# A two-layer decoder on one core: routing logits spread over two bodies, the choice of experts from shifted logits, and two small state-space steps one unit later

## The chip, the cores and the metric

The kernel runs on one core of a Trainium2 chip. The metric is the device time of one execution in microseconds (us), from three runs of the kernel before on the chip. Engines are named as in the profile: PE is TensorE, with PEld its weight loads, DVE is VectorE, ACT is ScalarE, POOL is GpSimd, SP is SyncE, which here only issues transfers.

## What is computed

The batch is 32 sequences of 128 tokens with 128 features. Six stages follow each other, each added to its input and normalised:

```
x = _layernorm(x + _L0_attn_ref(x, ...))        # stage 0, causal attention, 16 heads
x = _layernorm(x + _L0_xattn_ref(x, ctx, ...))  # stage 1, cross attention over 77 keys, with a temperature
x = _layernorm(x + _L0_ffn_ref(x, ...))         # stage 2, two of 8 linear experts
x = _layernorm(x + _L1_attn_ref(x, ...))        # stage 3, state space (Mamba), 16 states, 256 channels
x = _layernorm(x + _L1_xattn_ref(ctx, x, ...))  # stage 4, cross attention over 77 keys
x = _layernorm(x + _L1_ffn_ref(x, ...))         # stage 5, two of 8 gated experts and a shared one
```

Both expert stages choose two experts for each token from a softmax over 8 logits. At equal values the lower index comes first. The shape of it in stage 2:

```
logits = x @ router_w.T
probs = softmax(logits)
topk_vals, topk_idx = top_k(probs, 2)
```

In the state space a recurrence runs over the tokens of each sequence, for 256 channels by 16 states: `h = dA_t * h + dBu_t`, `y = sum over n of h * c_t`, where the factor of B and C come from a projection of `x`.

## The kernel before

Every engine has its own instruction stream, written out by hand, and semaphores between them. Each stage is a block: the next stage starts on any engine when all engines have reached the end of the block and the last store of the stage has landed (`all_stored` on SP). Sequences are worked on in groups of four, so a stage has eight groups (`NG`).

**Cross attention (stages 1 and 4).** A loop over bodies k, each with four steps j, holds work of several groups at different ages. For a sequence, PE does scores, then (`TURN` steps later) sixteen transposes of the probabilities in four parts (`turn`), one step later 16 small products with the values (`times_v`) and the output projection (`project_out`). POOL multiplies the probabilities by the inverse sums (`normalise`), ACT takes exponentials and copies each part out of PSUM, DVE takes maxima and sums. When four sequences are projected, DVE adds the residual (`resid`) and finds mean and variance, POOL the inverse root (`rstd`), ACT (stage 1) or DVE (stage 4) writes the normalised rows `ys`, SP stores them, PE turns them (`tail_pe`) and ACT copies them into `xT_all`. The last body is `LAST`, which is 10 in stage 1 and 9 in stage 4. In the last two bodies no new sequence enters: stage 1 turns its last four sequences at the steps (9, 1) to (9, 3) and (10, 0) and projects the last one at (10, 1), stage 4 turns its last at (8, 2) and projects the last at (8, 3).

**Routing.** The logits of a sequence are one product of 128 by 128 with 8 columns, which the hardware does in two passes, each with a weight load. Those of the first 28 sequences (`c.early`) are made within the cross attention before, by `early_logits`, in the last body, ahead of the last `tail_pe`. The last four follow in the next stage (`Routing.logits`). Then `Routing.choose` on DVE makes from the logits the maximum, the shifted logits, then waits for ACT's exponential, makes the sum, its inverse and the probabilities, and picks the best and the second best (`pick`, five instructions each). All work on 128 by 256 elements. Nearly every instruction is followed by an explicit `drain()` of DVE. Stage 2 then makes weights from it, stage 5 splits them into bf16 parts; PE, ACT and POOL have little else to do until that is done.

**State space (stage 3).** A group has 16 units k. For a unit PE broadcasts two states' B into PSUM (`broadcast_b`), DVE multiplies them (`drive_unit`) and scans (`scan_unit`), POOL multiplies by C (`read_unit`), PE sums (`sum_state`), ACT makes the decays (`decays`, two units ahead). Around the units every engine does the front of the next group h (`front_step(h, k)`) and the tail of the group before (`tail_step`). At k = 11 of the front PE projects B and C, ACT copies them out as bf16 and as f32 (`high`, `bc`), and a chain of small parts splits them: `rest` (DVE, k = 11), `mid` (ACT, k = 12), `rest2` (DVE, k = 13) and three copies into `parts` (ACT, k = 15). `broadcast_b(h, 0)`, which PE issues at k = 15, waits for `parts`. At k = 14 DVE makes `delta` of the next group between `drive_unit` and `scan_unit`, after the last unit `du`. The queue of each engine keeps the written order:

```
for k in range(U):
    drive_unit(g, k)
    if k == 14 and h is not None:
        make_delta(h, True)
    scan_unit(g, k)
    if tail is not None:
        tail_step(tail, k)
    if h is not None:
        front_step(h, k, True)
```

`gated_output` (tail, k = 1) needs the sums of the former group's last two units. At k = 6 the tail's residual needs `project_out`, which PE issues at k = 5. In the first four steps PE also has the convolutions of the next front.

Of the kernel before, what the change touches and what calls it, by code (L numbers as in the profile page):

```python
# [16 lines left out]
ALU = mybir.AluOpType  # L17
# [447 lines left out]
def cross_attention(c, nc, stage):  # L465
# [21 lines left out]
    BIASED, RESIDUAL, NORM, TAIL = ((2, 3), (3, 2), (3, 3), (3, 3)) if tempered else ((1, 2), (2, 0), (2, 1), (2, 3))  # L487
    sem, bank = c.sem, c.bank
# [113 lines left out]
    with nc.Block() as block:  # L602
# [119 lines left out]
        def _(pe):  # L722
# [94 lines left out]
            def early_logits():  # L817

                pe.wait_ge(shift_done, B + 1)
                pe.wait_ge(c.yT_copied, n0 + NG)  # L820
                for b in range(c.early):
                    pe.matmul(c.bank(0)[:, b * E:(b + 1) * E], c.xT_all[:, b * P:(b + 1) * P], c.router[:, :],
                              start=True, stop=True)

            def body(at):
# [6 lines left out]
                for j in range(G):  # L832
                    turns, values = there(at.k, j, TURN), there(at.k, j, TURN + 1)
                    if there(at.k, j):
                        scores(at, j)
                    if turns:
                        turn(at, j, 0)
                        turn(at, j, 1)
                    if values:
                        times_v(at, j)  # L840
                    if turns:
                        turn(at, j, 2)
                    for name in at.sides(j)[:1]:
                        side(name)
                    if turns:
                        turn(at, j, 3)
                    for name in at.sides(j)[1:]:
                        side(name)
                    if values:
                        project_out(at, j)  # L850
                    if (n := at.tail(j, TAIL)) is not None and not c.last:
                        pe.wait_ge(outT_copied, at.at(j, TURN + 1) + 2 if values else B + 1)
                        if not values:
                            pe.wait_ge(c.yT_copied, n + 1)
                        if at.k == LAST:
                            early_logits()
                        tail_pe(c, pe, n, pv_bank)

# [221 lines left out]
class Routing:  # L1080
# [23 lines left out]
    def choose(self, dve):  # L1104
# [8 lines left out]
        def pick(values, out):  # L1113

            dve.tensor_reduce(best[:, :], values[:, :, :], X, ALU.max)
            dve.drain()
            dve.tensor_tensor(key[:, :, :], values[:, :, :], spread(best), ALU.is_equal)
            dve.drain()
            dve.tensor_tensor(key[:, :, :], key[:, :, :], order, ALU.mult)
            dve.drain()  # L1120
# [4 lines left out]

        dve.wait_ge(self.logits_done, 1)
        dve.tensor_reduce(best[:, :], logits, X, ALU.max)
        dve.drain()
        dve.tensor_tensor(self.shifted[:, :, :], logits, spread(best), ALU.subtract).then_inc(self.shift_done, 1)
# [3 lines left out]
        dve.reciprocal(self.inverse[:, :], self.total[:, :])  # L1133
        dve.drain()
        dve.tensor_tensor(probs[:, :, :], probs[:, :, :], spread(self.inverse), ALU.mult)
        dve.drain()
        pick(probs, chosen)
        dve.scalar_tensor_tensor(left[:, :, :], chosen[:, :, :], -2.0, probs[:, :, :], ALU.mult, ALU.add)
        dve.drain()
        pick(left, self.w)  # L1140
        dve.tensor_tensor(chosen[:, :, :], chosen[:, :, :], self.w[:, :, :], ALU.add)
        dve.drain()
        dve.tensor_tensor(self.w[:, :, :], probs[:, :, :], chosen[:, :, :], ALU.mult)
# [426 lines left out]
def mamba(c, nc, stage):  # L1570
# [71 lines left out]
    with nc.Block() as block:  # L1642
# [180 lines left out]
        def _(act):  # L1823
# [4 lines left out]
            def front_step(h, k, former):  # L1828
# [39 lines left out]
                if k == 12:  # L1868
# [57 lines left out]
        def _(dve):  # L1926
            def front_step(h, k, former):
                if k == 11:
                    dve.wait_ge(bc_copied, h + 1)
                    dve.tensor_tensor(rest[:, :], late_bank[0:3 * BC, :], high[:, :], ALU.subtract).then_inc(rest_done, 1)  # L1930
                if k == 13:
# [286 lines left out]
```

## Time and profile before

| what | value |
|---|---|
| three runs of the kernel before | 2134.3, 2136.42, 2147.48 us (median 2136.42) |
| the profiled execution's own time | 2142.32 us |
| its span | 2140.5 us, 32798 instructions |
| PE busy | 1723.1 us, 80% |
| DVE busy | 1475.7 us, 69% |
| ACT busy | 1136.3 us, 53% |
| POOL busy | 1003.0 us, 47% |
| mean granted TensorE clock | 0.899 |

The shares are means over six stages with different limits. The page draws them in 40 slices of some 53.5 us: digits are tenths, PEclk is the granted clock.

```profile
PE   6999999988467877775688988889658997888886
DVE  3655656556699895444399999999958996455565
PEclk9999999999668775887799999999888997899999
```

Stage 1 lies in slices 10 to 17 (501 to 892 us), stage 2 in 892 to 1018, stage 3 in 1018 to 1591, stage 4 in 1591 to 1808, stage 5 after it.

### The profile page before, as it was taken

How to read it: one execution, taken by the hardware profiler on the slowest of the kernel's cores; microseconds unless marked ns; L12 is line 12 of the kernel's file. 1: busy time of each engine (PE TensorE's matmuls, PEld its weight loads, DVE VectorE, ACT ScalarE, POOL GpSimd, SP SyncE). 2: the span in 40 equal slices, each digit the busy share in tenths (PEclk: the TensorE clock that was granted, in tenths of full speed). 3: DMA queues.
4: the chain of work that ended last, by engine and by line, in shares of the span. 5: the costliest groups of instructions: out<-in, count | busy, mean ns of one | idle time of the engine just before them, and what ended most of it. 6: DMA issues, size and time to landing. Idle time of an engine off the chain costs nothing. (4 is left out here: it accounts for less than half of the span.)

```text
span 2140.5 us, 32798 instructions
## 1 busy us (share of the span) xinstructions
PE 1723.1 (80%) x10715; PEld 1042.8 (49%) x10810; DVE 1475.7 (69%) x2175; ACT 1136.3 (53%) x1945; POOL 1003.0 (47%) x838
## 2 busy tenths in 40 slices
PE   6999999988467877775688988889658997888886
PEld 5777777776245555532233333334225666333332
DVE  3655656556699895444399999999958996455565
ACT  3555555555388787455465656556415773333332
POOL 1222222222267666344277677777755764123232
PEclk9999999999668775887799999999888997899999
DMA  4000000000000000000111012210210100000000
GB/s 137 11 11 15 15 10 15 10 10 11 14 7 9 16 6 11 11 15 24 80 62 71 36 79 84 84 64 24 84 44 17 36 23 16 0 6 9 5 10 10
DMA packets 30950, 64.32 MB, mean 30 GB/s; under 512 B 5319, under 2 KB 18068, under 8 KB 26644
## 3 DMA queue, kind: packets, MB, share of 16 engines
q1 hardware_dynamic: 30868, 63.26, 8.1%
q8 instruction: 47, 0.77, 0.1%
q14 instruction: 35, 0.29, 0.0%
HBM read 48.30 MB, written 2.36 MB: 24 GB/s over the span
## 5 line engine op out<-in xcount | busy, mean ns | idle before, releaser
L1691 POOL TENSOR_TENSOR m_state<-m_state,m_c_wide 128x512 f32<-128x512 f32 x256 | 335.9, 1334 | 143.9 <-DVE m_state L1958 143.9
L235 POOL TENSOR_TENSOR probs<-probs,row_inv 128x512 f32<-128x512 f32 x128 | 130.5, 1041 | 387.1 <-DVE row_inv L443 387.1
L1958 DVE TENSOR_TENSOR_SCAN m_state<-m_decay,psum 128x1024 f32<-128x1024 f32 x128 | 292.6, 2286 | 10.8
L1773 PE MATMUL psum<-m_state,w_ident 128*128 128x512 f32 x512 | 260.0, 632 | 2.1 <-POOL m_state L1691 2.0
L1886 ACT ACTIVATE m_decay<-m_delta,m_minus_a 128x508 f32<-128x508 f32 x256 | 167.8, 710 | 135.8 <-DVE m_state L1958 81.3
L432 DVE TENSOR_REDUCE row_max<-psum 128x4 f32<-128x512 f32 x128 | 87.9, 686 | 201.2 <-PE psum L281 201.1
L669 POOL TENSOR_TENSOR s_probs<-s_probs,s_row_inv 128x1232 f32<-128x1232 f32 x64 | 143.9, 2248 | 110.0 <-DVE s_row_inv L1025 109.9
L787 PE MATMUL psum<-w_ident,s_probs 128*77 128x128 f32 x1024 | 173.7, 314 | 25.3 <-POOL s_probs L669 14.2
L920 ACT ACTIVATE s_probsT<-psum 77x512 f32<-77x512 f32 x256 | 143.5, 589 | 57.3 <-PE psum L787 56.4
L787 PEld LDWEIGHTS psum<-w_ident,s_probs 128*77 128x77 f32 x1024 | 132.3, 169 | 78.1 <-ACT s_probsT L920 33.3
L376 ACT ACTIVATE probs<-probs 128x512 f32<-128x512 f32 x128 | 80.7, 631 | 155.4 <-DVE probs L434 155.4
L1951 DVE TENSOR_TENSOR psum<-psum,m_du 128x1024 f32<-128x1024 f32 x128 | 155.1, 1212 | 4.1 <-issue 3.4
L1773 PEld LDWEIGHTS psum<-m_state,w_ident 128*128 128x128 f32 x512 | 104.4, 204 | 99.8 <-issue 69.9
L1762 PE MATMUL psum<-m_parts,part_rows 128*128 128x512 bf16 x233 | 78.0, 411 | 86.9 <-DVE m_state L1958 55.1
L1496 DVE SCALAR_TENSOR_TENSOR f_scaled<-psum,xT_all 128x512 f32<-128x512 f32 x64 | 44.3, 692 | 110.7 <-PE psum L1149 86.5
L990 DVE TENSOR_REDUCE s_row_max<-psum 128x16 f32<-128x1232 f32 x64 | 91.4, 1428 | 41.5 <-PE psum L743 41.5
L1379 POOL TENSOR_TENSOR f_expert_sum<-f_expert_sum,f_product 128x512 f32<-128x512 f32 x56 | 70.9, 1267 | 103.0 <-DVE f_product L1522 103.0
L1475 ACT ACTIVATE f_hidden<-psum,w_f_b 128x512 f32<-128x512 f32 x64 | 44.0, 687 | 138.2 <-PE psum L1421 107.1
L1762 PEld LDWEIGHTS psum<-m_parts,part_rows 128*128 128x128 bf16 x256 | 20.1, 101 | 169.5 <-DVE m_state L1958 103.6
L1023 DVE TENSOR_REDUCE s_row_sum<-s_probs 128x16 f32<-128x1232 f32 x64 | 91.3, 1427 | 10.8 <-ACT s_probs L881 10.8
L434 DVE TENSOR_TENSOR probs<-psum,row_max 128x512 f32<-128x512 f32 x128 | 88.6, 692 | 9.6
L305 PE MATMUL psum<-probsT,v 128*64 128x128 f32 x1024 | 70.0, 279 | 26.6 <-ACT probsT L383 26.2
(262 smaller groups left out, 3929.0 us busy)
## 6 DMA issues: line engine op xcount, KB each, us to landing
m_c_wide<-m_c_scratch SPq DMA_DIRECT2D x32, 1024.0 KB, 6.3
x_all<-ys SPq DMA_DIRECT2D x40, 256.0 KB, 2.3
ctxTs<-in_ctxT SPq DMA_DIRECT2D x16, 154.0 KB, 2.2
xTs<-in_xT SPq DMA_DIRECT2D x8, 256.0 KB, 2.6
xs<-in_x SPq DMA_DIRECT2D x8, 256.0 KB, 2.6
s_xT<-xT_all SPq DMA_DIRECT2D x8, 256.0 KB, 2.5
out<-ys SPq DMA_DIRECT2D x8, 256.0 KB, 2.3
w_f_w<-in_f_w SPq DMA_DIRECT2D x3, 512.0 KB
```

The lines of the kernel that those rows point to most:

```text
L235: pool.tensor_tensor(probs[:, q % 4, :, :], probs[:, q % 4, :, :], row_inv[:, q % 4, :].unsqueeze(2).broadcast_to([P, 4, P]), ALU.mult).th ...
L669: pool.tensor_tensor(probs[:, j, :, :], probs[:, j, :, :], inverse, ALU.mult).then_inc(normed, 1)
L787: last = pe.transpose(out[0:SC, m * P:(m + 1) * P], probs[:, (j - TURN) % G, k * HC + m, :], c.w["ident"][:, :])
L920: act.activation(probsT[0:SC, (j - TURN) % 2, k * HC:(k + 1) * HC, :], src, ACT.Copy).then_inc(ring_free, 1)
L990: dve.tensor_reduce(largest, score_banks, X, ALU.max)
L1023: dve.tensor_reduce(row_sum[:, own, :], probs[:, own, :, :], X, ALU.add)
L1691: pool.tensor_tensor(state[:, k % R, i, :], state[:, k % R, i, :], c_wide[:, k // 2 * 2 + i, :], ALU.mult)\
L1762: last = pe.matmul(drive_banks(k)[:, i, :], c.part_rows[:, n:n + 1].broadcast_to([P, P]), parts[:, :], start=True, stop=True)
L1773: last = pe.matmul(sum_bank[k % 2][:, :], c.w["ident"][:, :], state[:, k % R, i, :], start=False, stop=(k // 2 == NS // 2 - 1 and i == 1))
L1886: last = act.activation(by_sequence(decay[:, k % RD, i, :])[:, :, 1:], by_sequence(delta[:, t, :])[:, :, 1:], ACT.Exp, scale=minus_a[:, t, ...
L1951: dve.tensor_tensor(banks, banks, du[:, k % 2, :].unsqueeze(1).broadcast_to([P, 2, W]), ALU.mult)\
L1958: dve.tensor_tensor_scan(state[:, k % R, :, :].rearrange("p i c -> p (i c)"), decay[:, k % RD, :, :].rearrange("p i c -> p (i c)"), drive_ ...
```

## The change

Three edits. The names f_ and e_ belong to stages 5 and 2, m_ to stage 3.

```diff
+    ROUTED = {(LAST - 1, 1): range(0, 8), (LAST - 1, 2): range(8, 16), (LAST - 1, 3): range(16, 24),
+              (LAST, 1): range(24, c.early)}
...
-            def early_logits():
+            def early_logits(some):
                 pe.wait_ge(shift_done, B + 1)
-                pe.wait_ge(c.yT_copied, n0 + NG)
-                for b in range(c.early):
+                pe.wait_ge(c.yT_copied, n0 + some[-1] // G + 2)
+                for b in some:
...
-                        if at.k == LAST:
-                            early_logits()
                         tail_pe(c, pe, n, pv_bank)
+                    if (at.k, j) in ROUTED:
+                        early_logits(ROUTED[at.k, j])
...
+        shifted, w = self.shifted, self.w
         dve.wait_ge(self.logits_done, 1)
         dve.tensor_reduce(best[:, :], logits, X, ALU.max)
         dve.drain()
+        dve.tensor_tensor(shifted[:, :, :], logits, spread(best), ALU.subtract).then_inc(self.shift_done, 1)
+        dve.drain()
+        dve.scalar_tensor_tensor(key[:, :, :], shifted[:, :, :], 0.0, order, ALU.is_equal, ALU.mult)
+        dve.drain()
+        first_of_equal(chosen)
+        dve.scalar_tensor_tensor(left[:, :, :], chosen[:, :, :], -3e38, shifted[:, :, :], ALU.mult, ALU.add)
+        dve.drain()
+        dve.tensor_reduce(best[:, :], left[:, :, :], X, ALU.max)
+        dve.drain()
+        dve.tensor_tensor(key[:, :, :], left[:, :, :], spread(best), ALU.is_equal)
+        dve.drain()
+        dve.tensor_tensor(key[:, :, :], key[:, :, :], order, ALU.mult)
         dve.wait_ge(self.exp_done, 1)
         dve.tensor_reduce(self.total[:, :], probs[:, :, :], X, ALU.add)
         dve.drain()
         dve.reciprocal(self.inverse[:, :], self.total[:, :])
+        first_of_equal(w)
+        dve.tensor_tensor(probs[:, :, :], probs[:, :, :], spread(self.inverse), ALU.mult)
+        dve.tensor_tensor(chosen[:, :, :], chosen[:, :, :], w[:, :, :], ALU.add)
         dve.drain()
...
-                if k == 12:
+                if k == 13:
                     act.wait_ge(rest_done, h + 1)
                     act.activation(mid[:, :], rest[:, :], ACT.Copy).then_inc(mid_done, 1)
...
-                if k == 11:
+                if k == 12:
                     dve.wait_ge(bc_copied, h + 1)
...
-                if k == 13:
+                if k == 14:
                     dve.wait_ge(mid_done, h + 1)
```

`first_of_equal(out)` is the second half of the old `pick`: maximum of `key`, drain, comparison with it, drain. The second expert is still found by three instructions that make `key` and these two.

On PE at the end of stage 4, before: L787 are the transposes of `turn`, L801 `times_v`, L810 `project_out`, L124 `tail_pe`, L822 the early logits.

```order
L787 MATMUL psum<-w_ident,s_probs 77x128 x8
L810 MATMUL psum<-w_x_wo,s_heads_outT 128x128
L801 MATMUL psum<-s_probsT,s_v_spread 32x128 x16
L810 MATMUL psum<-w_x_wo,s_heads_outT 128x128
L124 MATMUL psum<-w_ident,ys 128x128 x4
L822 MATMUL psum<-w_f_router,xT_all 128x8 x28
L124 MATMUL psum<-w_ident,ys 128x128 x4
```

The same place now, from the projection of step (8, 1) on, with lines two higher:

```order
L812 MATMUL psum<-w_x_wo,s_heads_outT 128x128
L824 MATMUL psum<-w_f_router,xT_all 128x8 x8
L789 MATMUL psum<-w_ident,s_probs 77x128 x8
L803 MATMUL psum<-s_probsT,s_v_spread 32x128 x16
L789 MATMUL psum<-w_ident,s_probs 77x128 x8
L812 MATMUL psum<-w_x_wo,s_heads_outT 128x128
L824 MATMUL psum<-w_f_router,xT_all 128x8 x8
L803 MATMUL psum<-s_probsT,s_v_spread 32x128 x16
L812 MATMUL psum<-w_x_wo,s_heads_outT 128x128
L124 MATMUL psum<-w_ident,ys 128x128 x4
L824 MATMUL psum<-w_f_router,xT_all 128x8 x12
L124 MATMUL psum<-w_ident,ys 128x128 x4
```

Sixteen logits stand ahead of the last projection, twelve behind it. In stage 1 the pieces stand alike, with more transposes to come: 24 logits ahead of the last projection and 4 behind it:

```order
L812 MATMUL psum<-w_x_wo,s_heads_outT 128x128
L124 MATMUL psum<-w_ident,ys 128x128 x4
L824 MATMUL psum<-w_e_router,xT_all 128x8 x8
L789 MATMUL psum<-w_ident,s_probs 77x128 x8
L803 MATMUL psum<-s_probsT,s_v_spread 32x128 x16
L789 MATMUL psum<-w_ident,s_probs 77x128 x8
L812 MATMUL psum<-w_x_wo,s_heads_outT 128x128
L803 MATMUL psum<-s_probsT,s_v_spread 32x128 x16
L812 MATMUL psum<-w_x_wo,s_heads_outT 128x128
L824 MATMUL psum<-w_e_router,xT_all 128x8 x4
L124 MATMUL psum<-w_ident,ys 128x128 x4
```

These are steps (9, 3), (10, 0) and (10, 1); eight more logits stand after the projections of (9, 1) and of (9, 2).

On DVE in the loop of stage 3, units 12 to 15, before (L1951 is `drive_unit`, L1958 the scan, L1930 `rest`, L1933 `rest2`, L1940 `delta`):

```order
L1930 TENSOR_TENSOR m_rest<-psum,m_high 96x512
L1949 REGISTER_ALU
L1951 TENSOR_TENSOR psum<-psum,m_du 128x1024
L1958 SCALAR_TENSOR_TENSOR m_state<-m_decay,psum 128x1024
L1949 REGISTER_ALU
L1951 TENSOR_TENSOR psum<-psum,m_du 128x1024
L1958 SCALAR_TENSOR_TENSOR m_state<-m_decay,psum 128x1024
L1933 TENSOR_TENSOR m_rest<-m_rest,m_mid 96x512
```

And now, units 12 to 14 (lines three higher):

```order
L1933 TENSOR_TENSOR m_rest<-psum,m_high 96x512
L1952 REGISTER_ALU
L1954 TENSOR_TENSOR psum<-psum,m_du 128x1024
L1961 SCALAR_TENSOR_TENSOR m_state<-m_decay,psum 128x1024
L1952 REGISTER_ALU
L1954 TENSOR_TENSOR psum<-psum,m_du 128x1024
L1942 REGISTER_ALU
L1943 TENSOR_TENSOR m_delta<-m_positive,m_one_plus 128x1024
L1961 SCALAR_TENSOR_TENSOR m_state<-m_decay,psum 128x1024
L1936 TENSOR_TENSOR m_rest<-m_rest,m_mid 96x512
```

Both small steps stand one unit later: `rest` behind scan 12, `rest2` behind `delta` and scan 14. ACT's three copies into `parts` stay at k = 15.

## Rows read from the trace of the kernel before

**Rows 1.** Busy time by stretch, stage 3: us, PE, PEld, DVE, ACT, POOL, PEclk, DMA share, GB/s.

```profile
1018.00:1590.60 572.60, 464.22 (x1193) 195.67 (x1216) 496.60 (x396) 315.23 (x476) 386.62 (x292) 0.92 0.16 63
```

**Rows 2.** Timeline of DVE, stage 3: start, us, line, operation, idle before and releaser.

```profile
1102.37 0.69 DVE L1930 TENSOR_TENSOR m_rest<-psum,m_high 96x512 f32<-96x512 f32 x1 [1.74 <-ACT m_bc L1867]
...
1212.46 0.69 DVE L67 TENSOR_TENSOR resid<-psum,x_all 128x512 f32<-128x512 f32 x1 [0.73 <-PE psum L1784]
...
1234.29 0.69 DVE L1930 TENSOR_TENSOR m_rest<-psum,m_high 96x512 f32<-96x512 f32 x1 [1.90 <-ACT m_bc L1867]
...
1243.63 1.21 DVE L1940 TENSOR_TENSOR m_delta<-m_positive,m_one_plus 128x1024 f32<-128x1024 f32 x1
1244.76 2.28 DVE L1958 TENSOR_TENSOR_SCAN m_state<-m_decay,psum 128x1024 f32<-128x1024 f32 x1
...
1250.46 1.20 DVE L1944 TENSOR_TENSOR m_du<-m_delta,m_u 128x1024 f32<-128x1024 f32 x1
...
1277.95 0.67 DVE L67 TENSOR_TENSOR resid<-psum,x_all 128x512 f32<-128x512 f32 x1
```

**Rows 3.** Timeline of ACT, same group: the third copy into parts.

```profile
1247.45 0.63 ACT L1876 ACTIVATE m_parts<-m_rest 32x512 bf16<-32x512 f32 x1
```

**Rows 4.** Timeline of PE around the turn of two groups of stage 3.

```profile
1181.81 1.01 PE L1762 MATMUL psum<-m_parts,part_rows 128*128 128x512 bf16 x2 [3.85 <-ACT m_parts L1876]
...
1190.74 0.59 PE L1762 MATMUL psum<-m_parts,part_rows 128*128 128x512 bf16 x2
...
1248.22 0.59 PE L1762 MATMUL psum<-m_parts,part_rows 128*128 128x512 bf16 x2 [3.50 <-ACT m_parts L1876]
...
1255.92 0.59 PE L1762 MATMUL psum<-m_parts,part_rows 128*128 128x512 bf16 x2
...
1275.41 2.05 PE L1784 MATMUL psum<-w_m_out,m_y 128*128 128x128 f32 x16
```

**Rows 5.** Busy time by stretch, columns as in rows 1: clock and passes.

```profile
882.00:884.00 2.00, 2.00 (x20) 2.00 (x19) 1.24 (x10) 0.00 (x0) 0.54 (x1) 0.99 0.00 0
...
1249.20:1252.40 3.20, 3.20 (x7) 1.10 (x6) 2.63 (x3) 2.70 (x5) 2.20 (x2) 0.50 0.00 0
...
1785.00:1790.00 5.00, 4.82 (x64) 4.14 (x63) 3.55 (x12) 3.65 (x8) 4.89 (x5) 1.00 0.00 2
```

**Rows 6.** Timeline of DVE: the choice in stage 2, and two instructions without a drain.

```profile
894.07 0.42 DVE L1129 TENSOR_TENSOR e_r_shifted<-psum,e_r_best 128x256 f32<-128x256 f32 x1
...
902.48 0.43 DVE L1143 TENSOR_TENSOR e_r_w<-e_r_probs,e_r_chosen 128x256 f32<-128x256 f32 x1
...
1214.64 0.17 DVE L76 TENSOR_SCALAR minus_mean<-meanvar 128x4 f32<-128x4 f32 x1
1214.72 0.16 DVE L77 TENSOR_SCALAR var_eps<-meanvar 128x4 f32<-128x4 f32 x1
```

**Rows 7.** Timeline, the end of stage 1 and the first logits of stage 2.

```profile
864.13 0.66 PE L787 MATMUL psum<-w_ident,s_probs 128*77 128x128 f32 x4 [0.71 <-POOL s_probs L669]
...
880.43 0.49 PE L810 MATMUL psum<-w_x_wo,s_heads_outT 128*128 128x128 f32 x2 [0.39 <-ACT s_heads_outT L926]
...
884.86 1.65 ACT L113 ACTIVATE ys<-resid,shift,rstd 128x128 f32<-128x128 f32 x4 [4.48 <-POOL shift L103]
...
891.69 1.85 PE L1096 MATMUL psum<-w_e_router,xT_all 128*128 128x8 f32 x8 [0.94 <-PEq L602]
```

**Rows 8.** Timeline, the end of stage 4 and the first logits of stage 5.

```profile
1793.08 1.08 PE L801 MATMUL psum<-s_probsT,s_v_spread 77*32 77x128 f32 x32 [0.55 <-issue]
...
1798.56 1.12 DVE L87 TENSOR_SCALAR ys<-resid,meanvar,rstd 128x128 f32<-128x128 f32 x4 [1.13 <-POOL rstd L100]
...
1807.96 1.84 PE L1096 MATMUL psum<-w_f_router,xT_all 128*128 128x8 f32 x8 [0.94 <-PEq L602]
```

**Rows 9.** Timeline, the end of stage 2: its last normalised rows and stage 3's first instruction.

```profile
1013.39 1.65 ACT L1248 ACTIVATE ys<-e_rows,shift,rstd 128x128 f32<-128x128 f32 x4 [7.89 <-POOL shift L103]
...
1017.75 3.51 POOL L1703 MEMSET m_decay<- 128x4096 f32 x1 [4.40 <-POOLq L1176]
```

More of the change, by code:

```diff
@@ L1111, in spread, with first_of_equal @@
             return values[:, :].unsqueeze(2).broadcast_to(wide)
[L1113 to L1120, printed above, removed]
+        def first_of_equal(out):
             dve.tensor_reduce(best[:, :], key[:, :, :], X, ALU.max)
@@ L1128, in choose @@
         dve.drain()
-        dve.tensor_tensor(self.shifted[:, :, :], logits, spread(best), ALU.subtract).then_inc(self.shift_done, 1)
+        dve.tensor_tensor(shifted[:, :, :], logits, spread(best), ALU.subtract).then_inc(self.shift_done, 1)
[10 more added lines that the diff above has]
+        dve.tensor_tensor(key[:, :, :], key[:, :, :], order, ALU.mult)
         dve.wait_ge(self.exp_done, 1)
@@ L1133, in choose @@
         dve.reciprocal(self.inverse[:, :], self.total[:, :])
+        first_of_equal(w)
+        dve.tensor_tensor(probs[:, :, :], probs[:, :, :], spread(self.inverse), ALU.mult)
+        dve.tensor_tensor(chosen[:, :, :], chosen[:, :, :], w[:, :, :], ALU.add)
         dve.drain()
[L1135 to L1143, printed above, removed]
+        dve.tensor_tensor(w[:, :, :], probs[:, :, :], chosen[:, :, :], ALU.mult)
         dve.drain()
```

## The prediction

> **What bounds the kernel now.** I read the busy time by stage first, then the waits of DVE in stage 3, then the timelines at the two places where a cross attention ends. In stage 3 DVE is busy for 496.6 of 572.6 us [rows 1], and outside the stage's first and last 30 us it waits for little else than one thing: in each of the seven groups that prepare a next one it stands still ahead of `rest`, until ACT has copied B and C out. The first such wait is 1.74 us, the other six are 1.90 us [rows 2]. The reader is to see that these lie on DVE's own chain, with no idle time between them that could absorb a gain. At the ends of stages 1 and 4 PE is the engine to read: it does the 28 logits after the last projection, while DVE, POOL and ACT finish the last rows and then wait for PE. In the choice of stages 2 and 5 DVE works alone and all others wait.
>
> **Stage 3, what goes.** `rest` moves behind scan 12. `bc` was ready 1.90 us after scan 11 had ended, and drive and scan of unit 12 take some 3.5 us (pitch of two scans), so the wait is covered with 1.6 us to spare. Removed: 1.74 + 6 x 1.90 = **13.1 us**. The cover is `broadcast_b(12)`, which PE had issued before its projection of B and C. `mid` on ACT moves along behind `decays(15)`; ACT then stands still for `delta` anyway.
>
> **Stage 3, what is late next.** `rest2` moves behind scan 14, and the copies into `parts` now wait for it. Before, they waited for `delta`: it ended at 1244.84, ACT made one pair of decays, and the third copy ended at 1248.08 [rows 3], PE's broadcast began at 1248.22, which is 2.24 us ahead of `du` at 1250.46 [rows 2, 4]. Now, counted from the end of scan 14: `rest2` 0.6 us (0.69 less the overlap of starts), three copies 1.9 us, start of PE 0.15 us. `du` begins where it did, after rest2, drive 15 and scan 15: 0.6 + 3.4 us after scan 14. So the broadcast begins about 1.3 us ahead of `du` instead of 2.24: **0.9 us later** against DVE's chain. Queued behind that broadcast on PE are `sum_state(13)`, the next broadcasts, both convolutions, the sums for `gated_output` and `project_out`, and DVE's residual waits for the latter. PE had almost no idle time from 1248.22 on; `project_out` ended at 1277.46 [rows 4] for a residual that started at 1277.95 [rows 2]: 0.5 us to spare. In two of the six groups it was late already, by 0.73 us [rows 2].
>
> How late it will be depends on TensorE's clock. PE stands idle 3.5 to 3.85 us ahead of this broadcast [rows 4], and after such a wait the clock is granted at half, 0.50 or 1.2 GHz, for some us [rows 5]. From the first broadcast to the third took 7.7 us in the group shown and 8.9 us in the group at 1181.81, the one that ended late [rows 4]. PE's wait will be longer now (its own sums end with POOL's read of unit 12, which doesn't move much, while `parts` come later), so I expect the slow form more often. With the third broadcast 7.7 us after the first, it stands at `du` - 1.3 + 7.7 = 6.4 us, before it was 5.5; the residual is then 0.9 - 0.5 = 0.4 us late. With 8.9 us it is 0.4 + 1.2 = 1.6 us late. I take 0.9 us for each of six groups (the eighth group has no convolutions and has slack): 5.4, less the 2 x 0.73 that are paid now, so **+4.0 us**. Bounds: 0 per group gives -1.5, 1.6 per group gives +8.2. Stage 3: -13.1 + 4.0 = **-9.1 us**, between -14.6 and -4.9.
>
> **The choice.** Before, it took from the subtraction at 894.07 to the end of the product at 902.91, 8.84 us for 17 instructions [rows 6]. An instruction with a drain behind it comes to 0.50 us from start to start, and the wait for the exponential added about 0.5. Now 15 instructions follow from the subtraction on. The first seven intervals are 3.5 us and hide the exponential. Three places have no drain any more: `key` to `total`, the reciprocal to the next maximum, `probs` to `chosen`. Two independent instructions without a drain start before the former has ended: 0.08 us apart for one of 0.17 [rows 6], that is duration less 0.09. So: 7 x 0.50 + 0.34 + 0.49 + 0.27 + 2 x 0.50 + 0.34 + 0.50 + 0.43 = 6.9 us. Gain 1.9 us in each of two stages, **-3.8 us**; DVE alone works here, so it counts whole. The Trainium skill says in VectorE: DVE Perf Modes, The DRAIN you can't avoid, that the next DVE operation doesn't start until the pipe is empty and that leaving out semaphores between operations doesn't skip this. By that rule the three places stay at 0.50 us, the choice takes 7.35 us and the gain is 1.5 us each, 3.0 in all; the pair at 1214.64 speaks against it.
>
> **The end of stage 4.** A pass of a logit takes 0.10 us at full clock: 20 in 2.0 us [rows 5]. Eight logits are 16 passes, 1.65 us with their start. PE is busy with transposes and products without gaps in steps (8, 1) and (8, 2), 4.82 of 5.00 us [rows 5]. So the two pieces ahead of the last projection delay it by 3.3 us, less the 0.55 us that PE waited ahead of the last `times_v` [rows 8], now filled: 2.75. The normalised rows then end at 1799.68 + 2.75 = 1802.4. The other 12 logits need 2.5 us and lie beside that work (5 us from projection to rows). What comes last is then not PE, but the store: from the end of the last rows to the next stage took 2.71 us at the end of stage 2, where nothing else was late [rows 9]. Stage 5 starts at 1805.1 and not at 1807.96 [rows 8]: **-2.8 us**.
>
> **The end of stage 1.** Here three pieces, 24 logits, stand ahead of the last projection. PE's slack is the wait for POOL at the start of (9, 2) and of (9, 3), 0.71 us each [rows 7]. After `tail_pe` of (9, 3) it has none: the transposes of (10, 0) were ready. Delay of the last projection: 3 x 1.65 - 2 x 0.71 = 3.5 us. The rows end at 886.51 + 3.5 = 890.0 and stage 2 begins 2.71 us later, at 892.8, where it began at 891.69 [rows 7]: **+1.1 us**. So the same edit gains at one end and loses at the other: before, nearly half of the logits' 9 us were hidden here behind the last rows.
>
> **The sum.** -9.1 - 3.8 - 2.8 + 1.1 = **-14.6 us**. Against the profiled execution, 2142.3 us with a span of 2140.5, that is 2127.7. The profiled one lies 5.9 us above the median of the runs, 2136.4, and nothing says that the difference grows with the edit, so the predicted median is 2136.4 - 14.6 = **2121.8 us**.
>
> **Rivals.** First: PE isn't late in stage 3. The wait at k = 12, in which PE also stood still, goes too, and if the half clock falls elsewhere, the 13.1 us come whole and the two old waits go as well: -14.6 in stage 3, -20 in all, 2116. For it: in the group after the first one PE had time to spare. Against: the broadcast is later by construction in every group.
>
> Second: PE is late in full in all six groups: -4.9 in stage 3, -10.4 in all, 2126. For it: the group at 1181.81. Against: three of five groups ran the shorter form.
>
> Third, ending slower than before: the clock falls in the last bodies of both attentions. Before, it held for the first 3.3 us of logits (0.99 up to 884) and was at half behind it, with PE never idle. If eight logits between transposes are enough to bring it down, all that PE does from there to the last projection takes twice as long: from 864.13 to 880.43 [rows 7], less PE's waits, some 12 us of work in stage 1, and some 8 in the last ten of stage 4. That adds about 20 us to -14.6: 2142, slower than before. It decides as soon as the clock is at half from the first piece on in both stages. Against it: transposes alone run at clock 1.00 here, over 5 us [rows 5], and a piece is 1.65 us, half of what the clock stood before. The Trainium skill states in TensorE: Matmul & The Clock Gate, PE-mode transpose, that transposes don't count as PE being busy and don't release the full clock. By that rule the bodies made of transposes would hardly hold it; the row at 1785 shows otherwise.
>
> **How the numbers follow.** Forecast (-11 to -18): 0.55. First rival (-18 to -23): 0.18. Second (-6 to -11): 0.20. Third: 0.07. A measurement of this kernel can tell about 1% from no change, 21 us: below 2115 counts as faster, above 2158 as slower. The spread of the runs, 2134.3 to 2147.5, moves a median by some us either way. With that the first rival's far part is faster by over 1%: 0.15. Slower by over 1% needs more than the third rival's price: 0.03. The range leaves out the third rival and the farthest part of the first: 2112 to 2133.
>
> **What the profile after would show.** Step by step: no wait of DVE ahead of `rest` in the loop; a wait of 0.4 to 1.6 us ahead of the residual at k = 6 (or `gated_output`) in groups two to seven; a group some 1 to 1.5 us shorter on average than 65.8 to 66.1 us; the choice from subtraction to product in 6.9 us; stage 4's end some 2.8 us shorter, stage 1's 1.1 us longer, with clock 1.00 in the steps that hold logits. Wrong would make it: a wait ahead of `rest` that stays or comes up at another place of DVE's queue, and a stage 1 or 4 that moves by more than 4 us.

## The result and the profile after

| | kernel before | changed kernel |
|---|---|---|
| median, range and number of runs | 2135.36 us (2126.12 to 2147.48, 8) | 2123.49 us (2118.9 to 2127.52, 8) |
| profiled execution, its span | 2142.32, 2140.5 us | 2127.52, 2125.7 us |
| mean granted TensorE clock | 0.899 | 0.907 |

The ratio is 0.9941 with a 95% interval from 0.9919 to 0.9963: faster, by 0.6%. That is 12.6 us by the ratio and 11.9 us between the two medians. The two profiled executions lie 14.8 us apart; each lies at the upper end of its kernel's runs. The stage borders cut these 14.8 us up as follows (first logits of stages 2 and 5 on PE, first instruction of POOL in stages 3 and 4):

| place | before | after | measured | predicted |
|---|---|---|---|---|
| from the kernel's start to the projection of step (9, 1) in stage 1 | 863.03 | 864.98 | +1.95 | 0 |
| stage 1, from there to stage 2 | 28.66 | 34.37 | **+5.7** | **+1.1** |
| choice, stages 2 and 5 | 8.84, 8.74 | 7.17, 6.79 | -3.6 | -3.8 |
| stage 3 | 572.99 | 564.13 | -8.9 | -9.1 |
| stage 4, from step (8, 0) to stage 5 | 22.67 | 19.85 | -2.8 | -2.8 |
| the rest of stages 2, 4 and 5 | | | -0.8, -1.0, -5.4 | 0 |

The sum is -14.8. The table compares one execution of each kernel. Three of the four terms came out within 0.2 us. The fourth didn't, and the rows without an edit in them moved by several us too.

**Stage 3.** Busy time of each engine in it, with the granted clock in the third column from the end; it answers to [rows 1]:

```profile
1023.00:1587.00 564.00, 464.74 (x1193) 193.01 (x1216) 496.72 (x396) 316.65 (x476) 386.10 (x292) 0.93 0.16 64
```

The busy times of PE, DVE and POOL are what they were within 0.6 us, so the 9 us are waits. What DVE waits for in the loop, in total, times, longest:

```profile
DVE resid L67 <- PE psum L1787: 3.5, 5, 0.7
DVE psum L1954 <- issue: 2.6, 6, 0.6
DVE psum L1954 <- PE psum L1765: 1.4, 4, 0.4
DVE m_y L1971 <- PE psum L1776: 1.1, 3, 0.6
```

The wait ahead of `rest`, 13.1 us in seven groups before, has no line any more. In its place are 6.0 us behind PE, of which 1.5 were there before [rows 2]. In the timeline of the group that answers to [rows 2 to 4], first DVE, then PE:

```profile
1250.85 1.20 DVE L1947 TENSOR_TENSOR m_du<-m_delta,m_u 128x1024 f32<-128x1024 f32 x1
...
1279.83 0.69 DVE L67 TENSOR_TENSOR resid<-psum,x_all 128x512 f32<-128x512 f32 x1 [0.72 <-PE psum L1787]
```

```profile
1249.51 1.01 PE L1765 MATMUL psum<-m_parts,part_rows 128*128 128x512 bf16 x2 [4.89 <-ACT m_parts L1879]
1250.32 3.62 PE L1776 MATMUL psum<-m_state,w_ident 128*128 128x512 f32 x4
...
1277.61 2.05 PE L1787 MATMUL psum<-w_m_out,m_y 128*128 128x128 f32 x16
```

The broadcast begins 1.34 us ahead of `du`. PE had stood still for 4.89 us, where it was 3.50 in [rows 4], and then runs at half clock: its four sums take 3.62 us, where the same four took 3.08 before, with the fall a microsecond in, and take 1.88 at full clock.

**The end of stage 1.** Timeline of PE, answering to [rows 7]; L824 are the logits, L789 and L803 `turn` and `times_v`, L812 `project_out`:

```profile
870.09 1.85 PE L824 MATMUL psum<-w_e_router,xT_all 128*128 128x8 f32 x16
...
877.28 0.63 PE L124 MATMUL psum<-w_ident,ys 128*128 128x128 f32 x4 [2.14 <-ACT ys L113]
877.74 1.95 PE L824 MATMUL psum<-w_e_router,xT_all 128*128 128x8 f32 x16
879.55 1.97 PE L789 MATMUL psum<-w_ident,s_probs 128*77 128x128 f32 x8
881.45 1.94 PE L803 MATMUL psum<-s_probsT,s_v_spread 77*32 77x128 f32 x32
883.32 1.99 PE L789 MATMUL psum<-w_ident,s_probs 128*77 128x128 f32 x8
...
888.36 0.79 PE L812 MATMUL psum<-w_x_wo,s_heads_outT 128*128 128x128 f32 x2 [0.39 <-ACT s_heads_outT L928]
...
899.35 1.84 PE L1098 MATMUL psum<-w_e_router,xT_all 128*128 128x8 f32 x8 [3.37 <-PEq L604]
```

The second piece is followed by transposes at full speed. Behind the third, eight transposes take 1.97 us in place of 1.1, and it stays so up to the last projection. The window over it (clock 0.50), and the same kernel's end of stage 4 (clock 1.00):

```profile
879.60:885.00 5.40, 5.40 (x49) 4.62 (x50) 0.00 (x0) 1.98 (x4) 0.00 (x0) 0.50 0.00 0
...
1784.00:1792.00 8.00, 8.00 (x118) 7.37 (x116) 2.06 (x4) 3.33 (x7) 1.66 (x2) 1.00 0.09 35
```

**The end of stage 4**, PE, answering to [rows 8]. The twelve logits at 1793.18 lie beside the last rows. They take 4.27 us, because the clock falls to half 1 us into them, but PE still waits 0.44 us for the rows, and the next stage starts 2.76 us after their end (`ys` at 1796.64, for 1.11 us):

```profile
1792.42 0.49 PE L812 MATMUL psum<-w_x_wo,s_heads_outT 128*128 128x128 f32 x2 [0.40 <-ACT s_heads_outT L928]
...
1793.18 4.27 PE L824 MATMUL psum<-w_f_router,xT_all 128*128 128x8 f32 x24
1797.89 1.09 PE L124 MATMUL psum<-w_ident,ys 128*128 128x128 f32 x4 [0.44 <-DVE ys L87]
1800.51 1.84 PE L1098 MATMUL psum<-w_f_router,xT_all 128*128 128x8 f32 x8 [1.53 <-PEq L604]
```

**The choice**, DVE in stage 2, from [rows 6]'s first row to its second: 901.73 to 908.90.

```profile
901.73 0.42 DVE L1126 TENSOR_TENSOR e_r_shifted<-psum,e_r_best 128x256 f32<-128x256 f32 x1
...
905.60 0.42 DVE L1137 TENSOR_TENSOR e_r_key<-e_r_key,w_expert_order 128x256 f32<-128x256 f32 x1 [0.43 <-issue]
905.94 0.41 DVE L1139 TENSOR_REDUCE e_r_total<-e_r_probs 128x32 f32<-128x256 f32 x1
...
908.47 0.43 DVE L1146 TENSOR_TENSOR e_r_w<-e_r_probs,e_r_chosen 128x256 f32<-128x256 f32 x1
```

### The profile page after: what moved, and what is told of

It reads as the page before. It is cut to its first block and busy times, and to the rows that moved or that the text cites. A ratio compares the mean times of both kernels' runs of the same rounds, so it can differ in the third digit from the quotient of the medians.

```text
span 2125.7 us, 32792 instructions
## 1 busy us (share of the span) xinstructions
PE 1713.3 (81%) x10715; PEld 1034.2 (49%) x10810; DVE 1473.5 (69%) x2171; ACT 1139.7 (54%) x1945; POOL 1001.8 (47%) x838
## 5 line engine op out<-in xcount | busy, mean ns | idle before, releaser
L1961 DVE TENSOR_TENSOR_SCAN m_state<-m_decay,psum 128x1024 f32<-128x1024 f32 x128 | 292.6, 2286 | 10.8
L789 PE MATMUL psum<-w_ident,s_probs 128*77 128x128 f32 x1024 | 174.7, 316 | 24.4 <-POOL s_probs L671 14.2
L789 PEld LDWEIGHTS psum<-w_ident,s_probs 128*77 128x77 f32 x1024 | 133.4, 170 | 76.1 <-ACT s_probsT L922 32.4
L100 POOL TENSOR_TENSOR rstd<-var_eps,w_minus_half 128x4 f32<-128x4 f32 x48 | 48.8, 1016 | 101.1 <-DVE var_eps L1046 47.3
```

Source lines behind the costliest of these rows:

```text
L789: last = pe.transpose(out[0:SC, m * P:(m + 1) * P], probs[:, (j - TURN) % G, k * HC + m, :], c.w["ident"][:, :])
L1961: dve.tensor_tensor_scan(state[:, k % R, :, :].rearrange("p i c -> p (i c)"), decay[:, k % RD, :, :].rearrange("p i c -> p (i c)"), drive_ ...
```

## The experiments

Twelve experiments with eleven kernels, in four sets, each with runs of the kernel before beside it. Ratios are to that kernel.

**One edit at a time.** First the state-space edit alone (three lines of the diff on the kernel before), then the choice alone, then the spread logits alone.

> The kernel before with the state-space edit alone. My theory: the seven waits of DVE ahead of rest (13.1 us) go, and PE, whose first broadcast of the next group comes 0.9 us later against du, brings waits ahead of the residual, of gated_output and of a drive of 5 to 7 us in all, where 1.5 were: stage 3 is 8 to 10 us shorter, all else as before. A median of 2126 to 2128 beside 2135. Rival: the waits behind come from the other edits' shift of TensorE's clock, then stage 3 is 12 to 13 us shorter and the waits ahead of the residual stay at 1.5 us.

> The kernel before with the choice from shifted logits alone. My theory: from the subtraction to the last product 6.8 to 7.2 us in place of 8.8 in both expert stages, 3.5 us in all, and nothing else moves: a median of about 2132. Rival: stage 5 gains 7 us by this edit alone, because DVE's earlier end also lets TensorE reach its full clock sooner in the first group; then the median is 2128 or less.

> The kernel before with the spread of the logits alone. My theory: in stage 4 the last rows end later by some 2.8 us but stage 5 starts 2.5 to 3.5 us earlier; in stage 1 the last projection comes 3.5 us later at full clock, and 6 us later if the clock falls behind the third piece, so that stage 2 starts 1 to 6 us later: in sum between 2 us faster and 3 us slower, a median of 2133 to 2138. Rival (the spread is a gain in both stages): a median of 2130 or less, stage 2 starting no later than before.

| kernel | median, us | ratio, 95% interval |
|---|---|---|
| state space alone | 2126.48 | 0.9956, 0.9936 to 0.9975 |
| choice alone | 2131.08 | 0.9982, 0.9966 to 0.9998 |
| spread alone | 2135.13 | 0.9997, 0.998 to 1.0014 |

The three ratios less one add up to -0.65%, the whole change gave -0.59%. In stage 3 seven intervals from `du` to `du` sum to 457.7 us before, 448.1 in the changed kernel and 447.8 with the first edit alone. The two kernels without that edit, choice alone and spread alone, gave 455.8 and 457.0, so such a sum can move by 2 us with no edit in the stage. With the first edit alone the whole stage came out 12.3 us shorter, 560.7 in place of 573.0, which is the number that its rival named; but 2.4 us of that lie ahead of the first `du`, and the waits behind PE in the loop, which by the rival stay at 1.5 us, came to 5.3. The spread gains 3.0 us at the end of stage 4 in its profile (19.65 in place of 22.67), and loses 3.9 us in stage 1 (32.56 in place of 28.66): within the interval of its ratio its two halves cancel.

**Is PE late because of `rest2`?** The changed kernel with one line back:

```diff
-                if k == 14:
+                if k == 13:
                     dve.wait_ge(mid_done, h + 1)
```

> The changed kernel with rest2 back at unit 13 of DVE, rest and mid staying at 12 and 13. My theory (late parts): PE's first broadcast of the next group stands 2.2 us ahead of du again instead of 1.3, the waits of DVE ahead of residual, gated_output and drive fall from 6.0 us to 1 to 3 us, stage 3 is 3 to 5 us shorter than in the changed kernel: a median of 2119 to 2121. Rival (the waits come from the half clock alone, whatever the start): they stay at 5 to 6 us and the median stays at 2123.

2116.26 us, ratio 0.9912 (0.989 to 0.9935), below the 2119 to 2121 that were expected. The seven intervals sum to 441.9 us, 15.8 below before and 6.2 below the change. All six profiles with `rest2` back lie between 441.9 and 442.4, the four others that have the whole state-space edit together with the new choice between 448.1 and 448.5. What DVE waits for in the loop is down to one line, and the broadcast at the turn of the same group has waited 2.82 us and runs at full clock; it starts 2.24 us ahead of `du` (1242.88) again:

```profile
DVE psum L1954 <- issue: 3.0, 7, 0.6
```

```profile
1240.64 0.59 PE L1765 MATMUL psum<-m_parts,part_rows 128*128 128x512 bf16 x2 [2.82 <-ACT m_parts L1879]
1241.07 1.88 PE L1776 MATMUL psum<-m_state,w_ident 128*128 128x512 f32 x4
```

So 9.6 of the 15.8 us came through in the change, and the other 6.2 are the price of the second step that was moved. The half clock alone doesn't cost it: in this kernel too two of the broadcasts, at 1304.30 and 1495.25, run at half clock (1.01 us in place of 0.59), and no wait for PE follows.

**Where does the spread gain, and where lose?** The places of stage 1, or of both stages, with fewer pieces:

```diff
+    if tempered:                                       # only in stage 4
+        ROUTED = {(LAST, 1): range(0, c.early)}
```

```diff
+    ROUTED = {(LAST - 1, 1 if tempered else 2): range(0, 8), (LAST, 1): range(8, c.early)}   # one piece
```

> The changed kernel with the spread in stage 4 alone; in stage 1 all 28 logits stand behind the last projection again. Theory (three pieces and the clock's fall make stage 1 longer): from the projection of step (9, 1) to the first logits of stage 2 it is 26 to 29 us as without a spread, where it was 34.4 in the changed kernel and 32.6 with the spread alone, so 4 to 6 us are won: a median of 2117 to 2120. Rival (the loss at stage 1 was chance of that execution): the stretch stays at 32 us or more, the median at 2123.

> The changed kernel with one piece of 8 logits ahead of the last projection, at (9, 1) in stage 1, where PE waits 0.71 us anyway, and at (8, 2) in stage 4; the other 20 behind the last projection. My theory: the 20 need 4.7 us with the fall of the clock behind the first 3.3 us, and the last rows need 6.1 us in stage 1 and 5.1 in stage 4, so they are hidden; the projection is late by 0.9 and 1.1 us. Stage 1's stretch from (9, 1) to stage 2 is 27 us, stage 4's from (8, 0) to stage 5 18.2 us (22.7 before, 19.85 in the changed kernel). A median of 2115 to 2118. Rival (the clock is at half from the start of the 20): they need 7.4 us, PE is last again, and the stretches are 28.5 and 20 us.

> One piece of logits as in the run before this, rest2 at unit 13 and the new choice. If the three effects add up: the distance from one du to the next in stage 3 is 63.65 us, the stretches at the ends are 27 and 18.2 us, the choice 7.2 and 6.8 us: a median of 2108 to 2112 beside 2135, faster than the 2116 of rest2 at unit 13 alone. Rival (what is won at the ends is given back by the clock in the next stage): 2114 to 2116.

> The changed kernel with a drain at the three places of the choice where the edit left it out. My theory (an instruction without a drain starts 0.09 us before the former's end, one with a drain 0.07 behind it): the choice takes 7.3 us in stage 5 in place of 6.79 and the stages begin 0.5 us later. Rival (the engine waits for its pipe to be empty either way): 6.8 us as without them.

| kernel | median, us | ratio, 95% interval | end of stage 1 | end of stage 4 | choice |
|---|---|---|---|---|---|
| the change | 2123.49 | 0.9941, 0.9919 to 0.9963 | 34.37 | 19.85 | 7.17, 6.79 |
| spread in stage 4 only | 2121.25 | 0.9925, 0.99 to 0.995 | 28.4 | 19.85 | 7.18, 6.81 |
| one piece | 2121.06 | 0.9925, 0.9902 to 0.9949 | 28.37 | 21.90 | 7.18, 6.82 |
| one piece, `rest2` back | 2116.66 | 0.9903, 0.988 to 0.9927 | 26.56 | 23.09 | 7.17, 6.81 |
| drains back | 2124.2 | 0.9944, 0.9922 to 0.9965 | 31.54 | 19.65 | 7.71, 7.35 |

The ends are us of the profile from the projections of (9, 1) and (8, 0) to the next stage. With 28 logits at one place, the end of stage 1 is back at 28.4 us. The medians show little of it: 2121.25 us where 2117 to 2120 were expected, and the interval overlaps with that of the change. With one piece in stage 4, where I expected the twenty logits left behind to be hidden, they aren't: they begin with a wait of 0.78 us for `xT_all`, the clock is at half early in them, they take 7.98 us, PE comes last again, and the end takes 2.1 and 3.2 us more than with the full spread. Both kernels stay above the times that were expected, 2121.06 us for 2115 to 2118 and 2116.66 for 2108 to 2112. The drains, three lines, cost 0.54 us per choice:

```diff
         dve.tensor_tensor(key[:, :, :], key[:, :, :], order, ALU.mult)
+        dve.drain()
         dve.wait_ge(self.exp_done, 1)
```

(the other two stand behind the reciprocal and behind the product of `probs`).

There the last four instructions of the choice start 0.50 us apart, also the first two of these rows, which don't need each other:

```profile
903.00 0.43 DVE L1145 TENSOR_TENSOR e_r_probs<-e_r_probs,e_r_inverse 128x256 f32<-128x256 f32 x1
903.50 0.42 DVE L1147 TENSOR_TENSOR e_r_chosen<-e_r_chosen,e_r_w 128x256 f32<-128x256 f32 x1
904.00 0.43 DVE L1149 TENSOR_TENSOR e_r_w<-e_r_probs,e_r_chosen 128x256 f32<-128x256 f32 x1
```

**Why does the clock fall behind the third piece?** Four kernels of one form (runs e9 to e12), all with `rest2` back, all with stage 4 spread as in the change. In stage 1 the 28 logits stand as follows:

```diff
# e9: one place         ROUTED = {(LAST, 1): range(0, c.early)}
# e10: two pieces       ROUTED = {(LAST - 1, 1): range(0, 8), (LAST - 1, 2): range(8, 16), (LAST, 1): range(16, c.early)}
# e11: as in the change, the kernel of run e4 again
# e12: third piece a step later: e10's first two, then (LAST, 0): range(16, 24), (LAST, 1): range(24, c.early)
```

> The change with rest2 back at unit 13 on DVE and all 28 logits of stage 1 at one place, behind the projection at (10, 1), as before; stage 4 keeps its three places. Theory (the terms add): stage 3 is some 15 us shorter than before, each choice 1.6 to 1.9 us, stage 4's end 2.8 us, stage 1's end as before (28.4 us from the projection of step (9, 1) to the first logits of stage 2): 15.4 + 3.5 + 2.8 = 21.7 us off, ratio about 0.990, some 2 to 5 us below the kernel that only moves rest2 back. Rival: the 4 to 6 us that stage 1's end loses in the profiles are given back at the clock's next fall elsewhere, and this kernel is no faster than the one with rest2 back (its ratio 0.9912).

> As the run e9, but stage 1 has eight logits after the projection of (9, 1), eight after that of (9, 2) and the other twelve behind the projection at (10, 1): the third piece alone is away. Theory (the clock falls behind the third piece, whose transposes then run at half): with two pieces the clock stays at 1.00 up to the last projection, which comes 2 x 1.65 - 1.42 = 1.9 us later than without; the last projection to the rows' end 6.1 us, the next stage 2.8 to 4.6 us behind it, total from (9, 1) 28.1 to 29.9 us. Rival: any two pieces are enough to bring the clock down: the total is 31 us or more, as with three.

> The same kernel as run e4, beside e9 and e10 on one chip, with all three places of stage 1. Theory: stage 1's end shows again a step (9, 3) to (10, 0) of over 10 us in place of 5.9, and 31.5 to 34 us in all; its time lies 2 to 5 us above e9's. Rival (chance of one execution): the step is 5.9 to 7.5 us this time, and the times are equal.

> As run e10, but stage 1 has its third eight logits after the projection of step (10, 0), one step later than in the change, and four behind the last projection. Theory (the clock falls where eight logits follow PE's wait of 2.1 us for the normalised rows and the turn of them, not for the number of logits): step (9, 3) to (10, 0) stays at 5.9 us, the clock at 1.00 to the last projection, the piece costs 1.7 us less the 0.55 us that PE waits ahead of the last times_v, so 19.2 us from (9, 1) to the last projection and 28.1 us to the next stage. Rival (the third piece brings it down wherever it stands): step (10, 0) to (10, 1) takes 6 us or more in place of 3.6, the total is over 30 us.

| stage 1 | median, us | ratio, 95% interval | (9, 1) to last projection | step (9, 3) to (10, 0) | rows' end to stage 2 |
|---|---|---|---|---|---|
| one place | 2116.7 | 0.9922, 0.9892 to 0.9952 | 17.40 | 5.89 | 4.98 |
| two pieces | 2111.35 | 0.9900, 0.9868 to 0.9932 | 18.07 | 5.89 | 2.75 |
| as in the change | 2118.7 | 0.9929, 0.9905 to 0.9953 | 24.39 | 12.21 | 2.76 |
| third a step later | 2112.47 | 0.9900, 0.9875 to 0.9924 | 19.14 | 5.90 | 4.43 |

The last three rows carry the answer. With the same number of logits ahead of the last projection it comes after 24.39 us with the one place and after 19.14 with the other (19.2 was expected; to stage 2 it took 29.6 us and not 28.1, since SP waited 3.5 us for the store). The times agree: the six runs of the last kernel took 2110.49 to 2115.0 us, the nine of the kernel as in the change 2114.38 to 2124.19. These two were run on two chips, and the intervals of their ratios just overlap; on the chip of the latter the six runs with two pieces took 2107.46 to 2117.8. In all five profiles with a third piece behind the turn at (9, 3) (the change, spread alone, `rest2` back twice, drains back) that step took 10.35 to 12.21 us. In four of them the clock fell within the sixteen passes. In the repeated kernel it fell in the wait of 2.13 us ahead of them, and the four turns behind this wait were already slow:

```profile
874.43 1.09 PE L124 MATMUL psum<-w_ident,ys 128*128 128x128 f32 x4 [2.13 <-ACT ys L113]
875.31 3.42 PE L824 MATMUL psum<-w_e_router,xT_all 128*128 128x8 f32 x16
```

Nine profiles have transposes behind that wait. In eight of them the clock stayed at 1.00. In the ninth, the choice alone, which has no piece at all, it fell in the wait as well, and the step took 7.40 us:

```profile
872.96 1.09 PE L124 MATMUL psum<-w_ident,ys 128*128 128x128 f32 x4 [2.13 <-ACT ys L113]
873.84 1.91 PE L787 MATMUL psum<-w_ident,s_probs 128*77 128x128 f32 x8
```

So the wait can bring the clock down without the logits. With them behind it, it was down in five of five, without them in one of nine. That this is due to the place right behind the wait, and not for instance to the distance between the pieces (7.7 us from the second to the third in the change, 10.8 a step later), is argued; one kernel with one profile has the third piece elsewhere. PE in this last kernel, third piece at 878.23:

```profile
874.63 0.63 PE L124 MATMUL psum<-w_ident,ys 128*128 128x128 f32 x4 [2.13 <-ACT ys L113]
875.10 1.04 PE L792 MATMUL psum<-w_ident,s_probs 128*77 128x128 f32 x8
...
878.23 1.85 PE L827 MATMUL psum<-w_e_router,xT_all 128*128 128x8 f32 x16
880.01 1.08 PE L806 MATMUL psum<-s_probsT,s_v_spread 77*32 77x128 f32 x32
```

The wait of 2.13 us is the same as in the changed kernel. What follows it differs: transposes here, logits there. With two pieces the twelve logits behind the last projection also stay at full clock, and the store comes last; stage 2 starts 26.9 us after the projection of (9, 1), where 28.1 to 29.9 were expected:

```profile
882.41 2.74 PE L826 MATMUL psum<-w_e_router,xT_all 128*128 128x8 f32 x24
888.30 1.09 PE L124 MATMUL psum<-w_ident,ys 128*128 128x128 f32 x4 [3.15 <-ACT ys L113]
890.91 1.84 PE L1100 MATMUL psum<-w_e_router,xT_all 128*128 128x8 f32 x8 [1.53 <-PEq L606]
```

The kernel with two pieces has the lowest median of this study, 0.9900 against 0.9941; the intervals of all kernels with `rest2` back overlap. Its profile's span is 6.3 us shorter than that of the kernel with one place, of which the end of stage 1 is 1.6; stage 3 up to its first `du` is 3.5 us (37.1 in place of 40.6), with the clock at other levels. The two stretches of 5 us that begin 15 us behind that stage's start, first with two pieces, then with one place:

```profile
1028.50:1033.50 5.00, 2.77 (x6) 0.76 (x6) 0.00 (x0) 3.16 (x4) 0.00 (x0) 1.00 0.00 0
1033.50:1038.50 5.00, 2.20 (x4) 0.74 (x4) 0.00 (x0) 3.03 (x5) 0.00 (x0) 0.73 0.00 0
```

```profile
1031.80:1036.80 5.00, 3.40 (x4) 0.75 (x4) 0.00 (x0) 2.70 (x4) 0.00 (x0) 0.58 0.00 0
1036.80:1041.80 5.00, 2.78 (x4) 0.99 (x4) 0.00 (x0) 1.85 (x3) 0.00 (x0) 0.50 0.00 0
```

No edit stands there. Between one place and three the end of stage 1 differs by 4.8 us and the medians by 2.0, with spans 1.1 us the other way: there the rival, that other stages give it back, held for most of it. How much two pieces are worth over one place (the intervals overlap) stays open.

## Why the prediction was right, and where it wasn't

The measured median of 2123.49 us lies 1.7 us above the forecast 2121.8. The forecast change of 14.6 us compares with 11.9 between the medians: the runs of the kernel before had a median of 2135.36 this time and not 2136.4, which hid a part of the difference. By steps:

**The wait ahead of `rest` goes, 13.1 us.** Right, and it had no other engine behind it: with `rest2` back the intervals are 15.8 us shorter, 13.1 + 1.5 for the two old waits + 1.2 that weren't counted. These 1.2 are no more than what the sum moved by without an edit.

**The broadcast comes 1.3 us ahead of `du`, +4.0 us.** The mechanism was right to a tenth (1.34), and so was the chain through PE to the residual. Waits of 6.0 - 1.5 = 4.5 us appear in the change, 3.8 with that edit alone. Against the kernel in which PE isn't late it costs 6.2 us, where the prediction's own two cases stood 14.6 - 9.1 = 5.5 apart. So the stage's -8.9 beside the forecast -9.1 is in part luck: 15.8 less 6.2 in the loop, where 14.6 less 5.5 were forecast, and some 0.7 us lost outside it. What goes with it is the half clock behind PE's longer wait. In one group of the change PE waited only 3.67 us: there the clock stayed at 1.00, and DVE had no wait ahead of the residual.

```profile
1379.62 0.59 PE L1765 MATMUL psum<-m_parts,part_rows 128*128 128x512 bf16 x2 [3.67 <-ACT m_parts L1879]
1380.05 1.88 PE L1776 MATMUL psum<-m_state,w_ident 128*128 128x512 f32 x4
```

**The choice, 6.9 us each.** Measured 7.17 and 6.79; what stage 2 has more is a wait of 0.43 us ahead of the multiplication by `order` (L1137), which I haven't explained. The three places without a drain start 0.34, 0.27 and 0.34 us apart, as worked out. Putting the drains back costs 0.54 us. The Trainium skill's rule in VectorE: DVE Perf Modes, The DRAIN you can't avoid, taken for instructions without an explicit drain, gave 7.35 us; measured without them is 6.79 in stage 5, and 7.35 is what the kernel with drains takes. The same section of the Trainium skill adds that a next operation which isn't held starts earlier, and with that the trace agrees: 0.08 us before the end.

**The end of stage 4, -2.8.** Right in its total, with one size off: the twelve logits behind the last projection took 4.27 us in place of 2.5, since the clock fell in them, and stayed hidden by 0.44 us only. The last projection comes 2.51 us later (2.75 predicted), the store is last, and 2.76 us pass from the rows' end (2.71 predicted). The run with one piece shows why a part of the spread isn't enough: twenty logits behind the last projection are not hidden, twelve just are.

**The end of stage 1, +1.1.** This is the step that failed, also by the prediction's own sign, a stage 1 that moves by more than 4 us: "Delay of the last projection: 3 x 1.65 - 2 x 0.71 = 3.5 us", with clock 1.00. It was wrong in two sizes that pull against each other. The first two pieces cost only 0.34 us each, 0.67 together (18.07 less 17.40), since PE's waits in such a step are more than the one for POOL that I counted. In the kernel with one place, step (9, 2):

```profile
870.32 0.66 PE L791 MATMUL psum<-w_ident,s_probs 128*77 128x128 f32 x4 [0.71 <-POOL s_probs L673]
871.23 0.66 PE L791 MATMUL psum<-w_ident,s_probs 128*77 128x128 f32 x4 [0.25 <-ACT s_probsT L924]
```

There POOL's wait, ACT's wait and the issue between them are filled by the piece. The third cost 5.3 us in the change (5.98 less 0.67), in place of 1.65, because the clock fell within it and what follows ran at half. In the repeated kernel the same step was 6.3 us longer, with a clock that had fallen just ahead of the piece. One step later the piece costs 1.07. So what the third rival forecast, half clock from a piece of logits on, came at one of its places, from the third piece of stage 1 on, and not "from the first piece on in both stages": 4 to 6 us and not 20. That the logits bring it down there rests on the count, five of five against one of nine. Of the miss of 4.6 us, 2.5 is the last projection (5.98 in place of 3.5 us late), 0.3 the work from there to the rows' end, and 1.9 the store: 4.60 us from the rows' end to the next stage in place of 2.71.

The Trainium skill states in TensorE: Matmul & The Clock Gate, PE-mode transpose, that transposes don't count as PE being busy. The trace of the change doesn't bear that out: 8.00 us of transposes, small products and eight-column logits at the end of stage 4 ran at clock 1.00. No stretch of that length here has transposes alone. Behind the wait of 2.13 us, transposes kept the full clock in eight profiles and ran at half in one.

**What wasn't in the sum.** +1.95 us ahead of (9, 1), -0.8, -1.0 and -5.4 us in the rest of stages 2, 4 and 5 have no edit. That the total still came out near the forecast is in part owed to these: the edited places alone give -9.6 us. Stage 5 took 332.54, 329.45 and 327.59 us in the three profiles with the old choice, 328.64 with the drains back, and 325.2 to 325.8 in all ten others. Its choice accounts for 1.9 us. In the profiles before and after TensorE's half clock lay at different places of its groups: two 128x512 products took 1.91 us at 1830.62 before, 1.12 us at 1821.23 after. Why the new choice should settle that was not tried, and the runs of the choice alone (0.9982) give 3.8 us, with an interval from 0.4 to 7.3 us that leaves room for either.

## What to carry to other kernels

Take out of a chain one wait at a time: of small steps moved together, the first gained 15.8 us and `rest2` gave 6.2 of it back, because it fed the engine that was the next bound. When filler work goes into an engine's gaps, count all waits of the step (0.34 us net for 1.65 us of logits), but watch thin matmuls right behind a wait: here such a place went with half clock each time. An edit that is applied to two stages by one table should be priced and measured in each, as here it gained 2.8 us in one and lost 5.7 in the other.

## What the runs showed of the hardware

- After the same 2.13 us of waiting and four turns, 16 passes of eight-column matmuls had transposes at half speed behind them in five profiles of five (in one of these the clock had fallen in the wait already). With transposes in that place the clock kept 1.00 in eight profiles of nine, also in the one with the same logits a step later.
- A wait ahead isn't needed for the fall: 24 passes of logits behind 8 us at clock 1.00 in stage 4 brought it to 0.50 after 1 us (4.27 us in all), while the same 24 passes at the end of stage 1 with two pieces kept 1.00 (2.74 us).
- In stage 3 PE's waits of 2.82 and 3.67 us were followed by full clock, one of 4.89 us by 0.50. At 3.50 us it fell too, a microsecond into the work [rows 4, 5], so the length of the wait alone doesn't tell.
- From the last normalised rows to the next stage it takes 2.75 us or 4.1 to 4.6 us with PE long done (the same kernel had 4.13 in one profile and 2.76 in the next). SP waits 1.8 us for the store in the one case and 3.6 in the other, and the store takes 4.1 us to land in the latter. The change, then its kernel with two pieces:

```profile
SPq L604 <- DMA x_all<-ys: 3.6, 1, 3.6
```

```profile
SPq L606 <- DMA x_all<-ys: 1.8, 1, 1.8
```
